# Two engines add the heads in every chunk and share the final pass, in a new order of steps

## The edit

GpSimd adds five heads and VectorE three of every one of the first three chunks (heads 2, 5 and 7, gathered in head 2's tile and then added to `acc`); the last chunk stays at four and four. In `rstd` two instructions change places and a wait moves behind both. TensorE runs four products that nobody reads (`stir`) ahead of a wait in `z` and ahead of the wait in `x1_turn`, in each chunk. In the final pass VectorE adds the shared expert for chunks 2 and 3 and normalises chunk 3, which GpSimd and ScalarE did. The list ORDER is a new one; its core is shown, and `sh_down:3`, which stood behind the last slot, now stands ahead of `b_turn:17`.

```diff
 ORDER = steps_of("""
...
-    h_pack:0:0 h_pack:0:1 gate_b:1:1 out:1:0 acc_start:0 h_turn:0 gate_a:1:3 scale:0:0 scale:0:1 scale:0:2 scale:0:3
-    turn:1:0 scale:0:4 scale:0:5 gate_b:1:2 out:1:1 scale:0:6 gate_b:1:3 gate_a:1:4 turn:1:1 out:1:2 scale:0:7
-    gate_b:1:4 gate_a:1:5 gate_b:1:5 out:1:3 z:0 gate_a:1:6 gate_a:1:7 u:0 out:1:4 gate_b:1:6 u_turn:0 gate_b:1:7
...
-    b_down:36 b_up:38 b_out:36 b_down:37 b_out:37 b_down:38 b_out:38 sh_down:3 fin_add:0 fin_add:1 fin_sum:0
...
+    h_pack:0:0 h_pack:0:1 gate_b:1:1 gate_a:1:2 gate_b:1:2 h_turn:0 gate_a:1:3 scale:0:0 scale:0:1 scale:0:2 out:1:1
+    scale:0:3 scale:0:4 gate_b:1:3 scale:0:5 scale:0:6 gate_a:1:4 out:1:2 scale:0:7 gate_a:1:5 gate_b:1:4 z:0 u:0
+    weights:6 gate_a:1:6 out:1:3 turn:1:0 gate_b:1:5 u_turn:0 gate_b:1:6 x_stats:2 gate_a:1:7 out:1:4 gate_b:1:7
...
+    b_load:23 b_down:15 sh_down:2 b_out:14 b_load:24 b_down:16 b_load:25 b_load:26 sh_down:3 b_turn:17 b_turn:18
...
+    b_down:37 b_out:35 b_out:36 b_out:37 b_down:38 b_out:38 fin_add:0 fin_add:1 fin_sum:0 fin_add:2 fin_sum:1
...
@@ -338,9 +338,12 @@
         def bank(c, j):
             return (evens, odds)[j % 2][beside(c)]

-        def adds(c):
-
-            return (c + 1) * H if c < B - 1 else c * H + H // 2
+
+        OWN = [(2, 5, 7)] * (B - 1) + [(1, 3, 5, 7)]
+
+        def adds(c, h=H):
+
+            return sum(k not in OWN[n] for n in range(c + 1) for k in range(H if n < c else h))

         def place_of(s):

@@ -490,9 +493,12 @@
             def rstd(rs, mv, nm, var_ready, n, done):

                 pool.wait_ge(var_ready, n)
+                shifted = nc.gpsimd.tensor_scalar(out=rs, in0=mv[:, :, 1], scalar1=EPS, scalar2=None, op0=ALU.add)
+                shifted.then_inc(s_plink, 1)
+                links[0] += 1
                 if nm is not None:
                     nc.gpsimd.tensor_scalar(out=nm, in0=mv[:, :, 0], scalar1=-1.0, scalar2=None, op0=ALU.mult)
-                link(nc.gpsimd.tensor_scalar(out=rs, in0=mv[:, :, 1], scalar1=EPS, scalar2=None, op0=ALU.add))
+                pool.wait_ge(s_plink, links[0])
                 power = nc.gpsimd.tensor_tensor(out=rs, in0=rs, in1=mhalf[:, 0:T], op=ALU.pow)
                 if nm is None:
                     power.then_inc(done, 1)
@@ -556,13 +562,12 @@
                                         op=ALU.pow).then_inc(rstd_h, 1)

             def scale(c, h):
-                if c < B - 1 or h % 2 == 0:
-                    n = c * H + (h if c < B - 1 else h // 2)
+                if h not in OWN[c]:
                     pool.wait_ge(scaled, c * H + h + 1)
                     if h == 0:
                         pool.wait_ge(q_sum, c + 1)
                     else:
-                        pool.wait_ge(summed, n)
+                        pool.wait_ge(summed, adds(c, h))
                     nc.gpsimd.tensor_tensor(out=acc[:, c % 2, :], in0=acc[:, c % 2, :], in1=o_t[:, c % 2, h, :],
                                             op=ALU.add).then_inc(summed, 1)

@@ -615,14 +620,15 @@
                     oob_is_err=False).then_inc(ys_out[s % YS], 16)

             def fin_add(c):
-                pool.wait_ge(z_in[c], 16)
-                pool.wait_ge(sh_sb, c + 1)
-                nc.gpsimd.tensor_tensor(out=z_both[:, c, 1, :], in0=z_both[:, c, 1, :],
-                                        in1=sh[:, c, :, :].rearrange("p t e -> p (t e)"),
-                                        op=ALU.add).then_inc(z_sum, 1)
+                if c < 2:
+                    pool.wait_ge(z_in[c], 16)
+                    pool.wait_ge(sh_sb, c + 1)
+                    nc.gpsimd.tensor_tensor(out=z_both[:, c, 1, :], in0=z_both[:, c, 1, :],
+                                            in1=sh[:, c, :, :].rearrange("p t e -> p (t e)"),
+                                            op=ALU.add).then_inc(z_sum, 1)

             def fin_sum(c):
-                rstd(rs_b[:, c % 2, :], mv_b[:, c % 2], nm_b[:, c % 2, :], var_o, c + 1, rstd_o)
+                rstd(rs_b[:, c % 2, :], mv_b[:, c % 2], nm_b[:, c % 2, :] if c < B - 1 else None, var_o, c + 1, rstd_o)

             run({"weights": weights_lo, "bias_thirds": bias_thirds, "x2_split": x2_split, "selectors": selectors, "x_stats": x_stats, "h_var": h_var, "scale": scale,
                  "z": z, "proj": proj, "attention": attention, "x1_norm": x1_norm, "deal": deal,
@@ -715,16 +721,20 @@
                 nc.tensor.matmul(dst[:, :].rearrange("p (t n) -> p t n", n=P), one3[:, :], r3[:, k, :].unsqueeze(1).to_broadcast([3, T, P]),
                                  start=True, stop=False)

+            def stir(dst, n):
+
+                for _ in range(n):
+                    nc.tensor.matmul(dst[:, :].rearrange("p (t n) -> p t n", n=P), one3[:, :],
+                                     r3[:, 0, :].unsqueeze(1).to_broadcast([3, T, P]), start=True, stop=True)
+
             def z(c):
                 if c == 0:
                     pe.wait_ge(s_r3, 1)
                     pe.wait_ge(s_natb, 32)
                 pe.wait_ge(scaled, c * H + H - 1)
+                stir(bank(c, 0), 4)
                 bias_row(bank(c, 0), 0)
-                if c < B - 1:
-                    pe.wait_ge(summed, adds(c))
-                else:
-                    pe.wait_ge(whole, 1)
+                pe.wait_ge(whole, c + 1)
                 for t in range(T):
                     last = nc.tensor.matmul(bank(c, 0)[:, tile(t)], acc[:, c % 2, tile(t)],
                                             w_nat[:, NATIVE_AT["wout", 0, 0], :], start=False, stop=(t == T - 1))
@@ -1017,9 +1028,10 @@
                                      scale=xs[:, s % XS, E + 1:E + 2]).then_inc(by_sb, 1)

             def fin_out(c):
-                act.wait_ge(rstd_o, c + 1)
-                shifted(lambda t: f_t[:, c % 2, tile(t)], lambda t: f_t[:, c % 2, tile(t)], rs_b[:, c % 2],
-                        nm_b[:, c % 2]).then_inc(fin_n, 1)
+                if c < B - 1:
+                    act.wait_ge(rstd_o, c + 1)
+                    shifted(lambda t: f_t[:, c % 2, tile(t)], lambda t: f_t[:, c % 2, tile(t)], rs_b[:, c % 2],
+                            nm_b[:, c % 2]).then_inc(fin_n, 1)

             act.wait_ge(s_con, 3 * 16)
             run({"weights": weights_hi, "x_norm": x_norm, "attention": attention, "x1_norm": x1_norm, "b_turn": b_turn,
@@ -1109,8 +1121,8 @@

             def gate_b(c, h):
                 dve.wait_ge(b_sb, c * H + h + 1)
-                if c > 1:
-                    dve.wait_ge(summed, (c - 2) * H + h + 1)
+                if c > 1 and h not in OWN[c - 2]:
+                    dve.wait_ge(summed, adds(c - 2, h + 1))
                 nc.vector.tensor_tensor_scan(out=o_t[:, c % 2, h, :], data0=a_t[:, h % 2, :], data1=b_t[:, h % 2, :],
                                              initial=0.0, op0=ALU.mult, op1=ALU.add).then_inc(scan, 1)

@@ -1164,13 +1176,13 @@
                     v_tt(acc[:, c % 2, :], acc[:, c % 2, :], odds[k][:, :], ALU.add).then_inc(q_sum, 1)
                 dve.wait_ge(rb_mm, c * H + h + 1)
                 v_tt(heads_[:, h, :], heads_[:, h, :], bank(c, h)[:, :], ALU.mult).then_inc(scaled, 1)
-                if c == B - 1 and h % 2 == 1:
+                own = OWN[c][0]
+                if h in OWN[c][1:]:
                     dve.wait_ge(scaled, c * H + h + 1)
-                    if h > 1:
-                        link(v_tt(heads_[:, 1, :], heads_[:, 1, :], heads_[:, h, :], ALU.add))
-                    if h == H - 1:
-                        dve.wait_ge(summed, adds(c))
-                        v_tt(acc[:, c % 2, :], acc[:, c % 2, :], heads_[:, 1, :], ALU.add).then_inc(whole, 1)
+                    link(v_tt(heads_[:, own, :], heads_[:, own, :], heads_[:, h, :], ALU.add))
+                if h == H - 1:
+                    dve.wait_ge(summed, adds(c))
+                    v_tt(acc[:, c % 2, :], acc[:, c % 2, :], heads_[:, own, :], ALU.add).then_inc(whole, 1)

             def z(c):
                 k = beside(c)
@@ -1320,13 +1332,24 @@

             def fin_sum(c):
                 total = f_t[:, c % 2, :]
-                dve.wait_ge(z_sum, c + 1)
                 wait(dve, fin_sb, c - 1)
-                link(v_tt(total, z_both[:, c, 0, :], z_both[:, c, 1, :], ALU.add))
+                if c < 2:
+                    dve.wait_ge(z_sum, c + 1)
+                    link(v_tt(total, z_both[:, c, 0, :], z_both[:, c, 1, :], ALU.add))
+                else:
+                    dve.wait_ge(z_in[c], 16)
+                    dve.wait_ge(sh_sb, c + 1)
+                    link(v_tt(total, z_both[:, c, 0, :], z_both[:, c, 1, :], ALU.add))
+                    link(v_tt(total, total, sh[:, c, :, :].rearrange("p t e -> p (t e)"), ALU.add))
                 stats(lambda t: total[:, tile(t)], st_b, mv_b[:, c % 2], var_o)

             def fin_out(c):
-                dve.wait_ge(fin_n, c + 1)
+                if c < B - 1:
+                    dve.wait_ge(fin_n, c + 1)
+                else:
```

(54 more changed lines are left out.)

## What the kernel has to compute

```python
a  = tanh(einsum('ble,hde->blhd', ln(x), Wa_w) + Wa_b)          # 8 heads
bg = einsum('ble,hde->blhd', ln(x), Wb_w) + Wb_b
hs = scan over l of  h = a * h + bg
Dx = ln(x) @ D_w.T + D_b
out = _ln((einsum('blhd,hkd->blhk', hs, C_w) + C_b) * Dx[:, :, None, :], hn_g, hn_b)
sum_heads = (Dx + einsum('h,blhd->bld', head_w, out)) / 8
z = sum_heads @ Wout_w.T + Wout_b
u = z + _ln(z, norm_g, norm_b)
h_out = u + gelu(u @ ffn1_w.T + ffn1_b) @ ffn2_w.T + ffn2_b
x = x + ln(h_out @ proj_w.T + proj_b)
# mixture of experts on xf = ln(x): a shared one, and the best 2 of 8 by softmax(xf @ Wr)
y = shared(xf) + sum over the 2 of gate * (new_gelu(xf @ Wfc[e] + bfc[e]) @ Wproj[e] + bproj[e])
x = x + ln(y)
```

## Baseline

| what | value |
|---|---|
| median of 3 runs (lowest, highest) | 370.99 us (368.04, 375.82) |
| the profiled execution: time, span | 372.77 us, 371.0 us |
| busy: TensorE, VectorE, GpSimd, ScalarE | 290.0, 228.8, 212.1, 186.6 us |
| mean granted TensorE clock | 0.903 of full speed |

### Its profile

How to read it: one execution, slowest core, us unless ns; L and a number is a source line. 1 busy time by engine, 2 the same in 40 slices (tenths; PEclk the granted TensorE clock), 3 DMA queues, 4 the chain that set the end, 5 groups by cost and what they waited for, 6 DMA issues and landing times.

```text
span 371.0 us, 5959 instructions
## 1 busy us (share of the span) xinstructions
PE 290.0 (78%) x1544; PEld 218.8 (59%) x1544; DVE 228.8 (62%) x798; ACT 186.6 (50%) x420; POOL 212.1 (57%) x239
## 2 busy tenths in 40 slices
PE   1799788699699868958997786989799799999000
PEld 0565444455557555526766555857588699999000
DVE  3589999778586976775796858672543112221362
ACT  2466334174674518155422754484384568885033
POOL 4897959313858940652885644657527725555292
PEclk9999999899789969996998999689699989999655
DMA  7699930000001000000511211014343556761602
GB/s 216 196 366 407 391 101 1 0 2 1 0 16 44 1 0 2 0 0 2 158 50 37 73 43 28 9 47 151 83 129 99 151 151 180 194 193 33 226 29 84
DMA packets 23218, 36.10 MB, mean 97 GB/s; under 512 B 3614, under 2 KB 13186, under 8 KB 23058
## 3 DMA queue, kind: packets, MB, share of 16 engines
q1 hardware_dynamic: 20914, 31.49, 27.1%
q0 software_dynamic: 2272, 4.24, 3.4%
HBM read 21.82 MB, written 14.34 MB: 97 GB/s over the span
## 4 chain that ended last, share of the span: by engine, by line
PE 40%; DVE 22%; POOL 17%; issue 8%; ACT 7%; DMA 3%; DVEq 1%; SPq 1%; POOLq 0%; ACTq 0%
PE ps L844 8%; PE ps L864 8%; POOL acc L566 6%; DVE o_t L1114 4%; DVE o_t L1041 4%; POOL rs_h L555 3%; PE ps L635 3%; PE ps L809 3%; PE ps L641 3%; DVE st_h L1125 3%; PE ps L636 2%; PE ps L637 2%; PE ps L729 2%; PE ps L753 2%; DVE o_t L1047 2%
## 5 line engine op out<-in xcount | busy, mean ns | idle before, releaser
L612 POOL DMA_INDIRECT y_rows<-b_y,xs x39 | 38.4, 984 | 32.8 <-ACT b_y L1016 28.5
L1008 ACT ACTIVATE b_g<-ps,par 128x128 f32<-128x128 f32 x156 | 44.6, 370 | 24.6 <-PE ps L844 24.6
L566 POOL TENSOR_TENSOR acc<-acc,o_t 128x512 f32<-128x512 f32 x28 | 43.5, 1555 | 13.9 <-DVE o_t L1041 10.9
L1114 DVE TENSOR_TENSOR_SCAN o_t<-a_t,b_t 128x512 f32<-128x512 f32 x32 | 44.3, 1389 | 7.5 <-ACT b_t L945 7.4
L844 PE MATMUL ps<-bx,w_raw 128*128 128x128 f32 x312 | 46.1, 296 | 0.6 <-DVE bx L1311 0.6
L864 PE MATMUL ps<-e_dn,b_g 128*128 x312 | 42.9, 282 | 3.3 <-ACT b_g L1008 2.8
L1041 DVE TENSOR_TENSOR b_yb<-ps,bdn 128x128 f32<-128x128 f32 x39 | 11.4, 291 | 53.1 <-PE ps L864 53.1
L844 PEld LDWEIGHTS ps<-bx,w_raw 128*128 128x128 f32 x312 | 42.5, 211 | 2.3 <-issue 1.9
L635 PE MATMUL ps<-xT_hi,w_hi 128*128 128x512 f32 x72 | 38.9, 540 | 5.0 <-DVE xT_lo L1041 2.1
L864 PEld LDWEIGHTS ps<-e_dn,b_g 128*128 128x128 f32 x312 | 39.2, 196 | 5.3 <-issue 5.1
L941 ACT ACTIVATE a_t<-ps,par 128x512 f32<-128x512 f32 x32 | 22.0, 688 | 34.9 <-PE ps L637 34.5
(11 more groups left out here) (237 smaller groups left out, 580.9 us busy)
## 6 DMA issues: line engine op xcount, KB each, us to landing
w_raw<-weights SPq DMA_DIRECT2D x45, 256.0 KB, 4.0
x_rows<-blank SPq DMA_DIRECT2D x16, 520.0 KB, 7.6
xs<-x_rows SPq DMA_DIRECT2D x39, 65.0 KB, 2.2
e_dn<-native SPq DMA_DIRECT2D x1, 2048.0 KB, 12.3
o_t<-y_rows SPq DMA_DIRECT2D x4, 512.0 KB, 4.9
x_all<-emb SPq DMA_DIRECT2D x4, 256.0 KB, 7.8
out<-a_t SPq DMA_DIRECT2D x4, 256.0 KB, 2.3
w_nat<-native SPq DMA_DIRECT2D x1, 640.0 KB, 3.9
```

The source lines that it names most:

```text
L566: nc.gpsimd.tensor_tensor(out=acc[:, c % 2, :], in0=acc[:, c % 2, :], in1=o_t[:, c % 2, h, :], op=ALU.add).then_inc(summed, 1)
L612: nc.gpsimd.indirect_dma_start(out=y_rows, out_offset=bass.IndirectOffsetOnAxis(ap=xs[:, s % XS, E:E + 1].bitcast(u32), axis=0), in_=b_y[: ...
L1008: nc.scalar.activation(b_g[:, s % 2, tile(j)], u_bank(s)[:, tile(j)], ACT.Gelu_apprx_tanh, bias=par[:, bass.ds(e * F + (FC_B + F + j), 1)] ...
L1114: nc.vector.tensor_tensor_scan(out=o_t[:, c % 2, h, :], data0=a_t[:, h % 2, :], data1=b_t[:, h % 2, :], initial=0.0, op0=ALU.mult, op1=ALU ...
```

## Expected

The prediction took GpSimd's head-sum additions to bound the first three chunks, with VectorE nearly level. It summed 371 - 5 (split) - 1.5 (final pass) - 0.5 (list) = 364 us, range 355 to 373 us.

## On the chip

New time over old: 0.969, so faster.

The changed kernel takes 358.44 us (median of four runs, 355.45 to 359.75), the kernel before 370.31 us (four runs, 368.04 to 375.82). The ratio is 0.969, interval 0.960 to 0.978: about 3% faster, some 12 us. The profiled executions took 372.77 us before (span 371.0) and 358.19 us after (span 356.4), so the traces differ by 14.6 us, more than the medians.

The account below looks back on a forecast made before the run.

Parts of the forecast that it names:

- 5 us net for the split of the additions: Head sums of chunks 0 to 2: 8 us of earlier z, less some 3 us given back through later heads.
- 1.5 us for the final pass: End of kernel: two 1.26 us additions leave GpSimd, chunk 3's normalising goes from ScalarE to VectorE; 1.5 us gained.
- 0.5 us for the new list of steps: Order of issue, whole kernel: the new list may bring or cost some us; 0.5 us of gain added.
- nothing for the unread products: Ahead of waits in z and x1_turn: 32 products of 0.5 us, 16 us of TensorE where it waits; 0 us.
- faster by over 2%: Outcome for the whole kernel's time, chance 0.46, against 0.43 for within 2% and 0.11 for slower by over 2%.
- GpSimd's additions bound the head sum: First three chunks: waits run from one GpSimd addition to the next, then into z; three fewer free about 4.5 us.
- the 8 us that I had: z of the first three chunks earlier: about 4 us in chunk 0, about 2 us each in chunks 1 and 2.
- The 3 us given back by VectorE's added work: Chunks 0 to 2: 6 us added to VectorE, over 90% busy there, gives back some 3 us through later heads.
- the two things that I had named for the slower end, at 378 us: Unread products delay gates and expert products; added VectorE work holds up scans: 16/2 + 6 us less 7 us of gains.

## Afterwards

### Why the prediction was right on the time and wrong on where it comes from

I predicted 364 us (355 to 373), put together from 5 us net for the split of the additions, 1.5 us for the final pass, 0.5 us for the new list of steps and nothing for the unread products, with faster by over 2% as the likeliest of the three outcomes. Measured were 358.4 us, a ratio of 0.969. The direction and the range held; the gain was 12 us and not 7.

**The main cause is the new list of steps together with the split of the additions; under the old list the split gains little.** With the new list alone the kernel took 364.9 us, with the new list and all but the split 363.7 us, with all 358.4 us. With everything but the new list it took 374.7 us, slower than the kernel before. If the list (ratio 0.986) and the rest (1.016) were independent, both together would give about 1.00; they gave 0.969. Part of that 1.016 is the unread products, which cost 3 to 4 us under the old list and nothing under the new one. What the split and the shared final pass gain under the old list is read against the kernel with the products alone (375.3 us): 0.6 us by the medians, 2.3 us by the traces. The split by itself under the old list, without the products, was not run.

**The step that failed: the list.** I gave it 0.5 us and took the split's gain to stand on its own. Alone the list gave about 5 us by the ratio (0.986, interval 0.977 to 0.996) and 7.6 us by the medians, and with it the split pays 5.2 us. The reason is VectorE's room. From the first factor product of chunk 1 (the first product of the stretch in which the heads are scaled and added) to the end of its product z VectorE was busy 16.4 of 19.0 us before, since the old list also puts outputs, scans and statistics of chunk 2's heads there. The new list does more of those earlier, in the waits of the serial tail ahead, and VectorE is busy 11.9 of 17.5 us. Only then is there room for additions: with them it is busy 13.8 of 14.4 us. Under the old list they made it 17.7 of 17.8 us.

**GpSimd's additions bound the head sum: right, and more so than I had it.** The chain of waits before the change did end on two additions of 2 us each ahead of z, in chunk 1. I expected z 4 us earlier in chunk 0 and 2 us in each of chunks 1 and 2, because in those two the additions had gaps in which GpSimd waited for VectorE. That was misread for chunk 1: its eight additions ran without a gap for 14.4 us, like those of chunk 0. Under the new list the split took 3.3, 3.1 and 1.2 us off the stretch from the first factor product to z (16.9, 17.5 and 16.2 us became 13.6, 14.4 and 15.0). The sum, 7.6 us, is near the 8 us that I had, with chunk 0 less and chunk 1 more.

**The 3 us given back by VectorE's added work: the right mechanism, tied to the wrong thing.** How much is given back is set by the list. With the whole change under the old list, the stretches from first factor product to z were 1.4 and 1.2 us shorter than with the unread products alone in chunks 0 and 1, 0.8 us longer in chunk 2, and the same in chunk 3. In chunk 2 the chain of waits there runs on VectorE through statistics and outputs of chunk 3's heads, which z does not need. Under the new list the net of the split was 5.2 us by the medians, by chance the 5 us that I had named.

**The final pass, 1.5 us: the size about right, the cause wrong.** It became 2.4 us shorter (33.7 to 31.3 us), but the new list alone gives 2.2 of these with the work in the pass shared as before. It moves the last shared-expert product, 32 small products at the lower clock, away from the end. Before, the loads of the expert rows started 2.1 us after the last scatter had been issued, with the copy of that product, 0.6 us, ending just ahead; after, 1.3 us. Another 1.1 us is VectorE's first sum in the pass, which runs beside an addition of GpSimd: 1.80 us in the kernel before, 0.69 us with the new list alone and after. Giving VectorE the additions and the normalising of the last chunk is worth 0.4 us at most (33.7 to 33.3 us under the old list, 31.5 to 31.3 us under the new).

**The unread products, nothing either way: right under the new list, not under the old.** I had put them at 32 of 0.5 us; they took 0.39 us each. Without them the changed kernel took 357.9 us, with them 358.4. Added alone to the kernel before they cost 3 to 4 us (375.3 us, ratio 1.010). From first factor product to z of chunk 3 it took 22.0 us with them and 20.2 without: there four of them run for 2.07 us directly ahead of z, whose wait is over by then. This is the first of the two things that I had named for the slower end, at 378 us; the second, a VectorE that has no room, shows in chunk 2 under the old list.

**The clock, which the prediction left out.** In the thirteen runs of the kernel before, the time falls with the mean granted clock, from 374.4 us at 0.895 to 366.5 us at 0.929, about 2.3 us for 0.01. The mean rose from 0.910 to 0.928 with the change, so an estimate from these runs puts about 4 of the 12 us to it. By the traces it comes with the list, and no run held the clock fixed. Ahead of the final pass the traces have 47.8 us at the lower of the two clocks before, 23.9 us with the new list alone, 23.9 us after, and 41.0 us with everything but the new list. It is not the products that do it: without them the mean clock is 0.926, and with them under the old list 0.911. The Trainium skill says in "TensorE: Matmul & The Clock Gate", Part 1, that the lower clock is the default and that activity lifts it. Runs here agree for the new list: under it the drops ahead of `x1_turn` of chunks 0 and 1 are gone, where it puts products of later heads. But the 32 products added to the kernel before left the clock at 0.896 to 0.905. How much of the list's gain is the clock and how much the order itself was not taken apart.

### What to carry to other kernels

Work that is moved to another engine can pay only if that engine has room in the very stretch that is to be shortened, so read its busy share there, and then read what it is busy with. If that is work of the next stage, look at the order of issue first and at the move second. A change to the order can be worth more than the change it was made for, and the two are measured apart only by running each with the other's old form. Every other part of the change that stays in such a run, as the unread products did here, needs a run of its own to be read against.

### What the runs showed of the hardware

The unread products did nothing for the clock: at two places in each chunk, 32 of them, they left it at 0.896 to 0.905 in the kernel before (0.895 to 0.929 without).

In the kernel before, nine drops of the clock come ahead of the final pass. Five of them, 3.4 or 6.8 us long, begin at about 66, 97, 131, 165 and 200 us, inside the waits ahead of z and `x1_turn`. With the unread products alone they begin at the same times, though TensorE was busy 2.0 to 2.6 of the 3.5 us ahead of three of them, instead of 1.1 to 1.3. With the new list alone those in the two waits ahead of `x1_turn` (97 and 165 us) are gone, and two ahead of z stay, at about 62 and 127 us.

The same addition of 128 x 512 values takes GpSimd 1.28 us or about 2.0 us. The Trainium skill says in "SBUF — State Buffer", "SBUF: two separate sides", that VectorE and GpSimd share a pair of ports by an exclusive lock. The rows fit: two scans that take VectorE 1.2 us each alone took 3.8 us together at 62.2 us in the kernel before, while GpSimd was adding. No run here measures the lock by itself.

Which of two such instructions is the longer one can change with the list of steps. In the final pass an addition of GpSimd and a sum of VectorE start within 0.02 us of each other. In the kernel before GpSimd took 1.26 us and VectorE 1.80; with the new list alone GpSimd took 1.81 us and VectorE 0.69. These are VectorE's rows, kernel before and then new list alone:

```profile
349.23 1.80 DVE L1041 TENSOR_TENSOR acc<-o_t 128x512 f32<-128x512 f32 x1 [9.48 <-POOL o_t L620]
```
```profile
339.21 0.69 DVE L1041 TENSOR_TENSOR acc<-o_t 128x512 f32<-128x512 f32 x1 [8.52 <-POOL o_t L620]
```

The next step waits for VectorE's sum and not for that addition, so the second form is the shorter by 1.1 us.
